# Row maxima taken over halves of the keys and 20 units ahead instead of 22, with the auxiliary PSUM bank's uses placed anew

## The chip, the cores and the metric

The kernel runs on one core of one Trainium2 chip. Its time is the device time of one execution in microseconds; where several executions were timed, their median is given. All matrix work runs on TensorE (PE), which reads SBUF and writes PSUM, eight banks of 512 fp32 values on each of 128 partitions. DVE is VectorE, ACT is ScalarE, POOL is GpSimd, SP is SyncE, which here only issues transfers (DMAs). Each engine runs its own list of instructions in order; semaphores order them against each other.

## The reference

One transformer layer on x of shape (4, 1024, 128), fp32: a layer norm, then latent attention and a mixture of experts on the same normalised rows, and both added to x.

```python
c_q, c_kv = xn @ W_DQ + b_DQ, xn @ W_DKV + b_DKV                  # 32 latent columns each
q = concat(c_q @ W_UQ + b_UQ, c_q @ W_QR + b_QR)                  # 8 heads, 128 + 32
k = concat(c_kv @ W_UK + b_UK, xn @ W_KR + b_KR)                  # k_r is shared by the heads
o = softmax(q @ k.T / sqrt(160)) @ (c_kv @ W_UV + b_UV)           # 4 batches x 8 heads, 1024 x 1024 scores
attn = o @ W_O + b_O
top_w, top_idx = top_k(xn @ gate_w, 2); top_w = softmax(top_w)    # 4096 tokens, 8 experts
ffn = sum over the 2 chosen e of top_w * (gelu(xn @ w1[e] + b1[e]) @ w2[e] + b2[e])
out = x + attn + ffn
```

The inputs are drawn wide, so the softmax needs its row maxima subtracted.

## The kernel before

**Attention.** The latents are 32 columns, and the products with W_UK and W_UV are folded into the query's weights and into one output matrix, so that a head's scores are products of small latents. Values are split in high and low parts (`k_lh`, `k_h1`, `q_hh`, `q_l1`), so that two matmuls in a faster fp32 form give a product of nearly full fp32 precision. The row maximum and the bias enter the scores as further rows of `q_l1`, so the maxima of a block of queries must be known before its scores are made. They are made approximately, by a separate pass over high parts (`maxima`).

**Blocks, units, slots.** A block is 512 queries of one batch by 4 heads; there are 16 (`NBLOCKS`). A block has 16 units: for the scores and exponentials a unit is 128 keys by 2 heads, 1024 columns; for the maxima it is 128 queries of one head by all 1024 keys. Slot u (0 to 255; block b = u // 16, position s = u % 16) makes the scores of unit u and the maxima of unit m = u + `LEAD`, with LEAD = 22. Slots -22 to -1 are the lead: they make maxima only, and beside the first eight of them (`beside`) the latents of all tokens are still being made.

TensorE's order in a slot (`slot`, line 1199): scores of the first half of the unit's columns (two matmuls, L1158 and L1159), then in an even slot the second half and then the maxima, in an odd slot the maxima and then the second half; then the auxiliary bank's use; and in an even slot the context matmuls of the two units before (L1172, eight). The maxima are two matmuls (L1195), one for each half of the keys, into the two banks of `mx`, or, for odd units of the lead from 9 on (`early_max`), into the second scores buffer `sc[1]`. DVE reduces both banks by one instruction (L986) into a column of `mcol`. The next unit's two maxima matmuls wait until this reduction is over.

**The auxiliary bank.** One bank, `aux`, serves everything else, one use at a time. `aux_in_slot` says which use falls in which position: `("query", b, h)` makes a block's query for one head (L1082), read by ACT (high part, L595) and then DVE (low part, L945, in the next slot behind its reduction); `("bias", b, 0)` (L1089) is read by ACT (L601) right behind its exponential; `("sums", b, 0)` are the softmax's sums (L1118); `("max", b, 0)` transposes `mcol` (L1093), DVE negates it into `mrow` (L953), and SP moves it into `q_l1` by four transfers (L333), which the block's first scores wait for; `("out", b, 0)` is the output projection (L1125), added by DVE (L968); `("counts", 0, 0)`, in slot 8, are the routing's running counts (L1099), copied out by DVE in slot 9 (L849, L850). `fill` (line 1129) waits until the use before has been read.

**DVE's order in a slot** (line 977): at s = 10 the reciprocals of the sums (L957); the reduction of unit m; reading the auxiliary use of the slot before; the rows of maxima, where the slot transposes them; and a step of the routing (`route`) in slots 0 to 2 and 9 to 19. A chain of short operations on 128 x 256 values, the routing finds each token's two experts and its place in the sorted list. From slot 21 on ACT and POOL send the rows to their places.

**ACT** makes the exponentials (L637) and copies; **POOL** adds up the probabilities over the keys (L472), scales the context by the reciprocals (`scale_context`, L479) and starts the indirect transfers. Its list has `scale_context(b - 1)` at s = 14.

**The experts** run between slots 127 and 128: 39 tiles of 256 sorted rows. They use the PSUM banks of scores and maxima, so the slots stop meanwhile. Behind the last slot come the last block's sums, its output projection and the stores.

Of the kernel before, what the change touches and what calls it, by code (L numbers as in the profile page):

```python
# [12 lines left out]
P = 128  # L13
# [23 lines left out]
LEAD = BLOCK + 6  # L37
# [37 lines left out]
def aux_in_slot(u):  # L75

    b, s = u // BLOCK, u % BLOCK
    use = {1: ("query", b + 1, 3), 3: ("sums", b - 1, 0), 5: ("bias", b + 1, 0), 7: ("query", b + 2, 0),
           10: ("max", b + 1, 0), 11: ("query", b + 2, 1), 13: ("out", b - 2, 0), 15: ("query", b + 2, 2)}.get(s)
    if u == 8:  # L80
        use = ("counts", 0, 0)
    if u == UNITS - 1:
        use = ("out", NBLOCKS - 2, 0)
    if u == EXPERTS_AT + 3:
        use = None
    return use if use and 0 <= use[1] < NBLOCKS else None
# [39 lines left out]
def moe_transformer_layer(nc, x, up, weights, wo, consts, w1, w2, out):  # L126
    with ExitStack() as ctx:
# [27 lines left out]
        mcol = sb("mcol", [P, 2, BLOCK])  # L155
# [134 lines left out]
        max_done = sem("max_done")  # L290
        maxT_ready = sem("maxT_ready")
# [136 lines left out]
        def _(pool):  # L428
# [9 lines left out]
            pool.wait_ge(prep_zeroed, 1)  # L438
            pool.memset(k_h1[KD:P, :].bitcast(FP32), 1.0).then_inc(ones_set, 1)
# [74 lines left out]
            for u in range(UNITS):  # L514
# [4 lines left out]
                if u >= BLOCK and u % BLOCK == 14:  # L519
                    scale_context(u // BLOCK - 1)  # L520
# [7 lines left out]
        def _(act):  # L528
# [22 lines left out]
            def beside(i):  # L551
# [7 lines left out]
                if i == 2:  # L559
                    deviations(3)  # L560

# [115 lines left out]
        def _(dve):  # L677
# [299 lines left out]
            def slot(u):  # L977
# [6 lines left out]
                if m < UNITS:  # L984
                    dve.wait_ge(max_ready, m + 1)
                    dve.reduce_max(mcol[:, m // BLOCK % 2, m % BLOCK:m % BLOCK + 1],  # L986
                                   sc[1] if early_max(m) else mx, AX.X).then_inc(max_done, 1)
# [11 lines left out]

            dve.wait_ge(rstd_ready, 2)  # L1000
# [27 lines left out]
        def _(pe):  # L1028
# [62 lines left out]
            def transpose_max(b):  # L1091
                pe.wait_ge(max_done, (b + 1) * BLOCK)
                pe.transpose(aux[0:BLOCK, 0:P], mcol[:, b % 2, :], ident).then_inc(maxT_ready, 1)  # L1093
# [51 lines left out]
            def scores(u, i):  # L1145
# [6 lines left out]
                if u == 1:  # L1152
                    pe.wait_ge(max_done, LEAD)
# [9 lines left out]
            def add_context(u):  # L1163
# [5 lines left out]
                if b == NBLOCKS - 1 and kt == added(b):  # L1169
                    pe.wait_ge(max_done, UNITS)  # L1170
# [11 lines left out]
            def maxima(m):  # L1182
# [7 lines left out]
                if earlier:  # L1190
                    pe.wait_ge(max_done, earlier[-1] + 1)
                place = sc[1] if early_max(m) else mx
                at, q, tile = block_of(b)[0] * S, ring(b, h), slice(t * P, (t + 1) * P)
                for c in range(NC):
                    last = pe.matmul(place[:, c * QC:(c + 1) * QC], q_hh[:, q, tile],  # L1195
                                     k_lh[:, at + c * QC:at + (c + 1) * QC], start=True, stop=True)
                last.then_inc(max_ready, 1)
# [54 lines left out]
            def experts():  # L1252

                add_context(EXPERTS_AT - 1)
                pe.wait_ge(max_done, EXPERTS_AT + LEAD)
# [123 lines left out]
```

## Time and profile before

| | us |
|---|---|
| median of 3 timed runs | 842.82 |
| lowest, highest | 841.72, 843.68 |
| profiled execution, its own time | 841.18 |
| its span, first to last instruction | 839.4 |
| PE busy | 793.7 (95%), 4284 matmuls |
| DVE busy | 541.7 (65%) |
| ACT busy | 404.1 (48%) |
| POOL busy | 587.6 (70%) |
| TensorE's mean granted clock | 0.984 of full speed |

Rough places in the span: latents and lead until 79 us; slots 0 to 127 from 79 to 393; experts from 393 to 544; slots 128 to 255 from 544 to 831; the rest is the last output. A busy share is an average over these stages, so it does not say which engine a stage waits for; the chain that ended last and the idle time in front of instructions do. Matmul durations overlap, as TensorE is pipelined: one of 512 columns is shown as 0.39 us in the timeline and takes 0.23 of the chain. In the timeline and the list of waits, "<-" names what ended the idle time.

### The profile page before, as it was taken

How to read it: one execution, taken by the hardware profiler on the slowest of the kernel's cores; microseconds unless marked ns; L12 is line 12 of the kernel's file. 1: busy time of each engine (PE TensorE's matmuls, PEld its weight loads, DVE VectorE, ACT ScalarE, POOL GpSimd, SP SyncE). 2: the span in 40 equal slices, each digit the busy share in tenths (PEclk: the TensorE clock that was granted, in tenths of full speed). 3: DMA queues.
4: the chain of work that ended last, by engine and by line, in shares of the span. 5: the costliest groups of instructions: out<-in, count | busy, mean ns of one | idle time of the engine just before them, and what ended most of it. 6: DMA issues, size and time to landing. Idle time of an engine off the chain costs nothing.

```text
span 839.4 us, 12468 instructions
## 1 busy us (share of the span) xinstructions
PE 793.7 (95%) x4284; PEld 488.3 (58%) x4284; DVE 541.7 (65%) x881; ACT 404.1 (48%) x606; POOL 587.6 (70%) x361
## 2 busy tenths in 40 slices
PE   6787879999999999999999999999999999999996
PEld 5554434555555555554889989855555555555543
DVE  5889687656565565655778877766566666656303
ACT  3452434555455555554434434445555555554552
POOL 2470553979999999994354555578879797796980
PEclk9897999999999999999999999999999999999999
DMA  9930000111111111113677777522202121000120
GB/s 249 182 101 2 1 1 7 40 43 46 43 52 53 43 49 40 49 30 105 166 205 216 214 212 215 161 39 58 39 5 40 27 40 27 14 6 10 40 62 28
DMA packets 62966, 62.10 MB, mean 74 GB/s; under 512 B 10551, under 2 KB 47287, under 8 KB 62871
## 3 DMA queue, kind: packets, MB, share of 16 engines
q1 hardware_dynamic: 48504, 43.54, 20.5%
q0 software_dynamic: 5696, 13.58, 6.3%
q10 hardware_dynamic: 8704, 4.20, 1.8%
q8 instruction: 35, 0.57, 0.3%
q14 instruction: 27, 0.22, 0.1%
HBM read 41.89 MB, written 18.88 MB: 72 GB/s over the span
## 4 chain that ended last, share of the span: by engine, by line
PE 82%; DVE 9%; DMA 4%; ACT 2%; issue 2%; SPq 1%; DVEq 0%; ACTq 0%
PE ps L1158 16%; PE ps L1172 15%; PE ps L1195 14%; PE ps L1159 13%; PE ps L1240 5%; PE ps L1118 5%; PE ps L1230 4%; DVE mcol L986 3%; DMA w_t<-w 2%; PE ps L1082 2%; PE ps L1125 1%; ACT probs L637 1%; PE ps L1050 1%; DMA xg<-x_sorted 1%; PE ps L1221 1%
## 5 line engine op out<-in xcount | busy, mean ns | idle before, releaser
L986 DVE TENSOR_REDUCE mcol<-ps 128x1 f32<-128x1024 f32 x256 | 313.0, 1224 | 200.8 <-PE ps L1195 200.3
L637 ACT ACTIVATE probs<-ps 128x1024 f32<-128x1024 f32 x256 | 260.1, 1024 | 266.8 <-PE ps L1159 263.7
L472 POOL TENSOR_TENSOR psum<-psum,probs 128x1024 f32<-128x1024 f32 x134 | 318.4, 2444 | 3.1 <-ACT probs L637 2.1
L1158 PE MATMUL ps<-q_hh,k_lh 128*128 128x512 f32 x512 | 220.3, 430 | 0.0
L1159 PE MATMUL ps<-q_l,k_h 67*128 67x512 f32 x512 | 204.6, 400 | 0.0
L1195 PE MATMUL ps<-k_lh,q_hh 128*128 128x512 f32 x512 | 170.7, 416 | 21.1 <-DVE mcol L986 17.2
L1158 PEld LDWEIGHTS ps<-q_hh,k_lh 128*128 128x128 f32 x512 | 97.4, 190 | 134.6 <-ACT probs L637 104.0
L472 POOL TENSOR_TENSOR psum<-probs 128x1024 f32<-128x1024 f32 x32 | 77.9, 2446 | 101.2 <-PE ps L1118 64.2
L1172 PE MATMUL ps<-probs,ckv 128*32 128x512 f32 x1024 | 136.4, 605 | 2.4 <-ACT probs L637 2.4
L497 POOL DMA_INDIRECT y_of_tokens<-y_out,dst_of x78 | 75.5, 968 | 85.0 <-DVE y_out L930 73.2
L1195 PEld LDWEIGHTS ps<-k_lh,q_hh 128*128 128x128 f32 x512 | 84.8, 195 | 70.6 <-issue 61.6
L1159 PEld LDWEIGHTS ps<-q_l,k_h 67*128 67x128 f32 x512 | 97.9, 191 | 15.7
L590 ACT ACTIVATE h_t<-ps,w_t 128x256 f32<-128x256 f32 x156 | 61.1, 475 | 83.6 <-PE ps L1230 81.4
L1240 PE MATMUL ps<-h_t,w_t 128*128 128x256 f32 x312 | 73.8, 380 | 0.0
L488 POOL DMA_INDIRECT x_sorted<-stage,slot_of x64 | 63.0, 984 | 12.8 <-issue 6.7
L1230 PE MATMUL ps<-xgT,w_hl 128*128 128x256 f32 x468 | 68.2, 295 | 0.7 <-DVE xgT L903 0.4
L1230 PEld LDWEIGHTS ps<-xgT,w_hl 128*128 128x128 f32 x468 | 60.4, 190 | 6.1 <-issue 4.5
L1240 PEld LDWEIGHTS ps<-h_t,w_t 128*128 128x128 f32 x312 | 56.3, 191 | 5.9
L1172 PEld LDWEIGHTS ps<-probs,ckv 128*32 128x32 f32 x1024 | 20.2, 108 | 48.7 <-issue 42.1
L595 ACT ACTIVATE q_hh<-ps 128x512 fp32r<-128x512 f32 x64 | 37.8, 591 | 12.1 <-PE ps L1082 12.0
L945 DVE TENSOR_TENSOR q_l<-ps,q_hh 64x512 fp32r<-64x512 f32 x64 | 43.0, 672 | 0.8 <-ACT q_hh L595 0.8
L451 POOL TENSOR_SCALAR xn<-acc,mv,rstd 128x128 f32<-128x128 f32 x20 | 15.7, 800 | 29.1 <-DVE rstd L709 29.1
(146 smaller groups left out, 577.4 us busy)
## 6 DMA issues: line engine op xcount, KB each, us to landing
w_t<-w SPq DMA_DIRECT2D x39, 258.5 KB, 2.8
w_t<-w SPq DMA_DIRECT2D x39, 256.0 KB, 3.1
x_sorted<-zero_row SPq DMA_DIRECT2D x1, 5070.0 KB, 33.3
xg<-x_sorted SPq DMA_DIRECT2D x39, 130.0 KB, 2.6
stage<-x_normalised ACTq DMA_DIRECT2D x32, 128.0 KB, 2.1
acc<-y_of_tokens POOLq DMA_DIRECT2D x8, 512.0 KB, 5.8
packed_w<-reciprocals SPq DMA_DIRECT2D x15, 256.0 KB
acc<-x SPq DMA_DIRECT2D x4, 512.0 KB, 7.0
```

The source lines that it names most:

```text
L472: pool.tensor_tensor(psum[:, pair, :], before, probs[:, u % PROBS, :], ALU.add).then_inc(pool_added, 1)
L488: pool.indirect_dma_start(out=xs_dram, out_offset=bass.IndirectOffsetOnAxis(ap=slot_of[:, k, t:t + 1], axis=0), in_=stage[:, t % STAGED, k ...
L497: pool.indirect_dma_start(out=y_dram, out_offset=bass.IndirectOffsetOnAxis(ap=dst_of[:, i % 4, a:a + 1], axis=0), in_=y_out[:, i % 4, a, : ...
L590: act.activation(h_t[:, i % 2, f * SLOTS:(f + 1) * SLOTS], ps[:, f * 512:f * 512 + SLOTS], ACT.Gelu, bias=w2_t[:, i % 3, FT * D + f:FT * D ...
L637: act.activation(probs[:, u % PROBS, :], sc[u % 2], ACT.Exp, scale=SCALE).then_inc(probs_ready, 1)
L986: dve.reduce_max(mcol[:, m // BLOCK % 2, m % BLOCK:m % BLOCK + 1], sc[1] if early_max(m) else mx, AX.X).then_inc(max_done, 1)
L1158: pe.matmul(sc[u % 2][:, here], k_lh[:, at:at + P], q_hh[:, q, :], start=True, stop=False)
L1159: last = pe.matmul(sc[u % 2][:, here], k_h1[0:QS, at:at + P], q_l1[0:QS, q, :], start=False, stop=True)
L1172: last = pe.matmul(cx[h * DC:(h + 1) * DC, :], ckv[:, block_of(b)[0] * KT + kt, :], probs[:, (u - 1 + h // 2) % PROBS, h % 2 * QC:(h % 2 + ...
L1195: last = pe.matmul(place[:, c * QC:(c + 1) * QC], q_hh[:, q, tile], k_lh[:, at + c * QC:at + (c + 1) * QC], start=True, stop=True)
L1230: last = pe.matmul(ps[:, f * 512:f * 512 + SLOTS], w1_hl[:, i % 2, w, f * P:(f + 1) * P], xgT[:, i % 2, v, :], start=(w == v), stop=(w == 1))
L1240: last = pe.matmul(mx[:, 512:512 + SLOTS], w2_t[:, i % 3, f * P:(f + 1) * P], h_t[:, i % 2, f * SLOTS:(f + 1) * SLOTS], start=(f == 0), st ...
```

## The change

The two maxima matmuls of a unit each get their own increment of `max_ready`, DVE reduces each half by itself into `mcol[..., c]`, and the next unit's matmul of a half waits for the reduction of that half alone. This holds for units from 20 on; units of the lead are still reduced by one instruction, which counts for two on both semaphores and leaves the second column at the value that POOL wrote at the start, -3.0e38. When a block's 16 units are reduced, a further small DVE instruction joins the halves into `mbest`, which TensorE transposes in place of `mcol`. LEAD goes from 22 to 20.

The auxiliary uses move: the query of head 0 from position 7 to 9, head 1 from 11 to 13, head 2 from 15 to 1 and head 3 from 1 to 5 of the next block; bias from 5 to 7; maxima from 10 to 12; the output projection from 13 to 15. The last block has a list of its own. `scale_context` moves with them. ACT computes one exponential of a spare value in slot -1.

```diff
-LEAD = BLOCK + 6
+LEAD = BLOCK + 4
...
-    use = {1: ("query", b + 1, 3), 3: ("sums", b - 1, 0), 5: ("bias", b + 1, 0), 7: ("query", b + 2, 0),
-           10: ("max", b + 1, 0), 11: ("query", b + 2, 1), 13: ("out", b - 2, 0), 15: ("query", b + 2, 2)}.get(s)
+    use = {1: ("query", b + 1, 2), 3: ("sums", b - 1, 0), 5: ("query", b + 1, 3), 7: ("bias", b + 1, 0),
+           9: ("query", b + 2, 0), 12: ("max", b + 1, 0), 13: ("query", b + 2, 1), 15: ("out", b - 2, 0)}.get(s)
+    if b == NBLOCKS - 1:
+        use = {3: ("sums", b - 1, 0), 9: ("out", b - 2, 0), 15: ("out", b - 1, 0)}.get(s)
...
-    if u == UNITS - 1:
-        use = ("out", NBLOCKS - 2, 0)
...
-        mcol = sb("mcol", [P, 2, BLOCK])
+        mcol = sb("mcol", [P, 2, BLOCK, NC])
+        mbest = sb("mbest", [P, BLOCK])
...
+            pool.memset(mcol[:, :, :, :], -3.0e38).then_inc(lowest_set, 1)
+            pool.wait_ge(lowest_set, 1)
...
-                if u >= BLOCK and u % BLOCK == 14:
-                    scale_context(u // BLOCK - 1)
+                if u >= 2 * BLOCK and u % BLOCK == 1:
+                    scale_context(u // BLOCK - 2)
+                if u == UNITS - 2:
+                    scale_context(NBLOCKS - 2)
...
+                if i == LEAD - 1:
+                    act.activation(spare[:, 1:2], spare[:, 0:1], ACT.Exp)
...
-                    dve.wait_ge(max_ready, m + 1)
-                    dve.reduce_max(mcol[:, m // BLOCK % 2, m % BLOCK:m % BLOCK + 1],
-                                   sc[1] if early_max(m) else mx, AX.X).then_inc(max_done, 1)
+                    into = mcol[:, m // BLOCK % 2, m % BLOCK, :]
+                    if m < LEAD:
+                        dve.wait_ge(max_ready, NC * (m + 1))
+                        dve.reduce_max(into[:, 0:1], sc[1] if early_max(m) else mx, AX.X).then_inc(max_done, NC)
+                    else:
+                        for c in range(NC):
+                            dve.wait_ge(max_ready, NC * m + c + 1)
+                            dve.reduce_max(into[:, c:c + 1], mx[:, c * QC:(c + 1) * QC], AX.X).then_inc(max_done, 1)
+                    if m % BLOCK == BLOCK - 1:
+                        dve.wait_ge(max_done, NC * (m + 1))
+                        dve.reduce_max(mbest[:, :], mcol[:, m // BLOCK % 2, :, :], AX.X).then_inc(max_joined, 1)
...
-                pe.wait_ge(max_done, (b + 1) * BLOCK)
-                pe.transpose(aux[0:BLOCK, 0:P], mcol[:, b % 2, :], ident).then_inc(maxT_ready, 1)
+                pe.wait_ge(max_joined, b + 1)
+                pe.transpose(aux[0:BLOCK, 0:P], mbest[:, :], ident).then_inc(maxT_ready, 1)
...
-                if earlier:
-                    pe.wait_ge(max_done, earlier[-1] + 1)
...
                 for c in range(NC):
+                    if earlier and (c == 0 or m >= LEAD):
+                        n = earlier[-1]
+                        pe.wait_ge(max_done, NC * n + (c + 1 if n >= LEAD else NC))
                     last = pe.matmul(place[:, c * QC:(c + 1) * QC], q_hh[:, q, tile],
                                      k_lh[:, at + c * QC:at + (c + 1) * QC], start=True, stop=True)
-                last.then_inc(max_ready, 1)
+                    if m >= LEAD:
+                        last.then_inc(max_ready, 1)
+                if m < LEAD:
+                    last.then_inc(max_ready, NC)
```

Three more waits on `max_done` (the scores of slot 1, the last block's context, the entry of the experts) count in halves.

## Rows read from the trace of the kernel before

**Rows 1.** Busy time of each engine in three stretches, with the granted clock.

```profile
60.00:80.00 20.00, 14.97 (x36) 8.24 (x37) 18.23 (x18) 2.75 (x5) 0.00 (x0) 0.71 0.01 1
80.00:100.00 20.00, 14.81 (x57) 8.78 (x56) 15.91 (x24) 7.55 (x10) 7.17 (x3) 0.86 0.00 0
...
249.10:286.50 37.40, 37.39 (x200) 20.34 (x199) 22.90 (x24) 19.82 (x28) 35.23 (x23) 1.00 0.15 45
```

**Rows 2.** List of waits: waiter, releaser, us in total, times, longest.

```profile
PE ps L1195 <- DVE mcol L986: 17.2, 17, 2.5
```

**Rows 3.** Costliest groups by form, DVE alone.

```profile
L986 DVE TENSOR_REDUCE mcol<-ps 128x1 f32<-128x1024 f32 x256 | 313.0, 1224 | 200.8 <-PE ps L1195 200.3
L945 DVE TENSOR_TENSOR q_l<-ps,q_hh 64x512 fp32r<-64x512 f32 x64 | 43.0, 672 | 0.8 <-ACT q_hh L595 0.8
...
L921 DVE TENSOR_SCALAR yT<-ps,w_t 128x256 f32<-128x256 f32 x39 | 18.9, 485 | 19.1 <-PE ps L1240 18.9
```

**Rows 4.** Chain that ended last (start, us, what), block 2, slots 9 to 14.

```profile
189.53 0.23 PE ps L1159
...
190.00 0.24 PE ps L1159
...
190.71 0.70 PE ps L1195 x2
...
195.28 0.49 PE ps L1195 x2
...
197.42 0.47 PE ps L1195 x2
...
198.35 0.89 PE ps L1125 x8
```

**Rows 5.** Timeline of slot 5 of block 2: weight loads and matmuls.

```profile
180.06 0.32 PEld L1195 LDWEIGHTS ps<-k_lh,q_hh 128*128 128x128 f32 x2 [0.15 <-issue]
180.18 0.63 PE L1195 MATMUL ps<-k_lh,q_hh 128*128 128x512 f32 x2
```

**Rows 6.** Timeline of the lead's end and slots 0 to 3.

```profile
73.21 2.46 SPq L333 DMA_DIRECT2D q_l<-mrow  x4
...
76.66 3.47 DVE L986 TENSOR_REDUCE mcol<-ps 128x1 f32<-128x1024 f32 x3
...
79.63 1.28 ACT L637 ACT_TABLE_LOAD   x1
...
80.05 0.18 DVE L833 COPY tags<-packed_c 128x64 f32<-128x64 f32 x1
...
80.92 1.02 ACT L637 ACTIVATE probs<-ps 128x1024 f32<-128x1024 f32 x1
...
90.88 1.22 DVE L986 TENSOR_REDUCE mcol<-ps 128x1 f32<-128x1024 f32 x1
...
92.24 1.02 PE L1195 MATMUL ps<-k_lh,q_hh 128*128 128x512 f32 x2 [2.53 <-DVE mcol L986]
```

**Rows 7.** Timeline of slots 8 and 9, PE and DVE.

```profile
106.74 0.70 PE L1099 MATMUL ps<-w_t,packed_c 128*128 128x256 f32 x2 [1.91 <-DVE q_l L945]
...
110.04 1.23 DVE L986 TENSOR_REDUCE mcol<-ps 128x1 f32<-128x1024 f32 x1 [3.35 <-PE ps L1195]
...
111.63 0.42 DVE L850 COPY w_t<-ps 128x256 f32<-128x256 f32 x1
```

**Rows 8.** Timeline of DVE alone, slots 10 to 17.

```profile
112.22 1.23 DVE L986 TENSOR_REDUCE mcol<-ps 128x1 f32<-128x1024 f32 x1 [0.17 <-PE ps L1195]
...
116.43 1.23 DVE L986 TENSOR_REDUCE mcol<-ps 128x1 f32<-128x1024 f32 x1
...
132.91 1.23 DVE L986 TENSOR_REDUCE mcol<-ps 128x1 f32<-128x1024 f32 x1
```

**Rows 9.** Timeline at the end of slot 127, ahead of the experts.

```profile
391.37 1.06 PE L1172 MATMUL ps<-probs,ckv 128*32 128x512 f32 x8 [0.88 <-ACT probs L637]
```

**Rows 10.** Timeline of slot 250, with no maxima left.

```profile
815.52 1.06 PE L1172 MATMUL ps<-probs,ckv 128*32 128x512 f32 x8 [0.18 <-ACT probs L637]
```

More of the change, by code:

```diff
@@ L290, in moe_transformer_layer @@
         max_done = sem("max_done")
+        max_joined = sem("max_joined")
+        lowest_set = sem("lowest_set")
         maxT_ready = sem("maxT_ready")
@@ L998, in slot @@
                     route(u - 5)
+            dve.wait_ge(lowest_set, 1)
             dve.wait_ge(rstd_ready, 2)
@@ L1152, in scores @@
                 if u == 1:
-                    pe.wait_ge(max_done, LEAD)
+                    pe.wait_ge(max_done, NC * LEAD)
                 if u >= 2:
@@ L1169, in add_context @@
                 if b == NBLOCKS - 1 and kt == added(b):
-                    pe.wait_ge(max_done, UNITS)
+                    pe.wait_ge(max_done, NC * UNITS)
                 for h in range(GROUP):
@@ L1254, in experts @@
                 add_context(EXPERTS_AT - 1)
-                pe.wait_ge(max_done, EXPERTS_AT + LEAD)
+                pe.wait_ge(max_done, NC * (EXPERTS_AT + LEAD))
                 slots_in(0)
```

## The prediction

> **What bounds the kernel now.** Read the busy table first. In a full block (249 to 286 us) TensorE is busy for 37.39 of 37.40 us at full clock, with DVE at 22.9 and GpSimd at 35.2; in 60 to 80 us it is the other way round: DVE 18.23 of 20, TensorE 14.97 and that at a mean clock of 0.71 [rows 1]. So there are two regimes. In the lead (slots -22 to -1) and in the slots that carry the routing, the reductions and routing steps on DVE set the pace; from slot 20 on TensorE does, except for the experts, which this change hardly touches. The list of waits says how often TensorE waits for a reduction: 17.2 us in 17 long waits [rows 2]. The chain of a steady block shows a smaller kind: a pair of maxima matmuls takes 0.47 us, but 0.70 in slot 10 [rows 4]. Such 0.70 pieces stand in the chain 16 times between 136 and 785 us, leaving out the first two pairs behind the experts: slot 10 of blocks 1 to 13, and three more behind odd slots that use no auxiliary bank. Their cause is the spacing: from the end of an odd slot's maxima to the next slot's there are six matmuls of 0.235, 1.41 us (seven with an auxiliary use), against one reduction of 1.22 [rows 3] and its hand-over on both sides. The other even slots take 0.48 to 0.49.
>
> **1. Maxima by halves, steady state.** A half costs DVE one instruction over 512 elements. No such row exists; two forms from the same bank kind bound it: L945, 512 columns, 672 ns, and the line through L986 (1024, 1224 ns) and L921 (256, 485 ns), which gives 1224 - 512 x 0.962 = 731 ns [rows 3]. I take 0.69. Three reductions queued back to back took 3.47 us, 1.12 apart after the first [rows 6], so each costs 0.08 to 0.10 less in a queue: two halves cost 1.20 to 1.30 where one whole cost 1.14, I take +0.09 per unit. Per block that is 1.4 us on a DVE that has 14 us to spare: hidden. In return the first half is read 0.23 us earlier, and the next unit's first matmul needs the first half only, out some 0.6 us sooner than the whole was. The second needs the second half, which ends about 1.1 us behind its unit's last matmul, against 1.26 before, and is itself due 0.23 later. The 16 pieces of 0.70 fall to 0.47: 16 x 0.23 = 3.7 us. The 0.01 to 0.02 in the other even slots, seven a block over 13 blocks, come to 0.9 to 1.8; I take 0.6, since the new wait may keep part. Together 4.3 us. What is late next in these slots is the weight load behind the second half, by some 0.1 to 0.2 us of margin.
>
> **2. The added wait and increment on TensorE.** The 236 units behind the lead get one wait more between the two matmuls and one increment more. In slot 5 of block 2 the first load of a pair began 0.15 us after the loader fell idle, yet its matmul followed 0.12 after it and the pair took its usual time [rows 5]. A matmul with an increment (189.53) and one without (190.00) both take 0.23 to 0.24 [rows 4]. So I take nothing. Upper bound: if the second load is put off by 0.11 and its whole 0.19 is then exposed, 0.30 against 0.234 is 0.066 per unit, 15.6 us in all. Lower bound zero.
>
> By the Trainium skill, TensorE: Matmul & The Clock Gate, section "The cost: per-tile semaphore tail", each further increment serializes at 26.3 ns; 236 of them would be 6.2 us by its figure, and the sum would come out near zero. The two matmuls just named do not show such a step.
>
> **3. The lead, 20 instead of 22 units.** Counted by unit the order of auxiliary uses in the lead is nearly unchanged, so DVE reaches unit 19 at the same moment, and the slots with scores begin two units earlier. Units 19 to 21 are the three reductions from 76.66, and routing starts at 80.05 [rows 6]; without the last two it starts at 76.66 + 1.23 = 77.89, 2.16 us sooner. From there to the end of slot 2's reduction (90.88 + 1.22) DVE is busy throughout. The later place of head 2's query takes one low part, 0.60, out of that stretch; three split reductions add 0.27. DVE gains 2.5 us there. TensorE's pair at 92.24 then runs its first half under DVE's second, 0.42 at the half clock it has there: 2.9 us gained at slot 3. The scores of slot 0 need the rows of maxima, whose four transfers are issued from 73.21 over 2.46 us [rows 6]; should they land as late as 78, the routing step that DVE then runs ahead of its next reduction still covers it.
>
> **4. Auxiliary uses placed anew.** Before, the counts of slot 8 waited 1.91 us for DVE to read slot 7's query [rows 7]. Slot 7 now holds the bias, which ACT alone reads right behind its exponential: about 0.1 is left, +1.8 us. But slot 9 now holds a query that needs the bank the counts are in, and DVE copies them only behind slot 9's reduction. Before, from the end of that copy (111.63 + 0.42) to slot 11's reduction (116.43) passed 4.38 us, 2.9 of it routing, which began when slot 10's reduction (112.22, 1.14 in a queue) and 0.2 for the rows of maxima were over [rows 7, 8]. Now between them stand the query and five matmuls (6 x 0.235 = 1.4) plus 0.35 of hand-over, a reduction of 1.2, the query's low part 0.6 and the same 2.9 of routing: 6.4 us. That loses 2.05. From 116.43 to the end of slot 17's reduction (132.91 + 1.23) DVE has no gap worth naming [rows 8]: seven split reductions add 0.6, the join of the halves 0.2 and the rows of maxima, moved here, 0.2; one low part fewer takes off 0.6 and the overlapped first half 0.24. That loses 0.2. In steady blocks the join (16 pairs, one of some 0.2 us) is due at slot 12; DVE is done with it some 1.5 us behind slot 11's maxima, TensorE comes after 1.88: hidden. The rows of maxima leave at slot 12 instead of 10, four slots (9 us) ahead of their use, for transfers issued within 2.5. SyncE has bias, sums and reciprocals ahead of it in the same order as before. GpSimd's context scaling moves from slot 14 to slot 1, where that engine waits for the sums anyway; its ACT and SyncE waiters come many slots later.
>
> **5. The edge of the experts.** In slot 127 TensorE stood 0.88 us before the context matmuls, waiting for an exponential, behind a query of 0.23 [rows 9]. The output projection (eight small matmuls, 0.89 [rows 4]) now stands there instead, and fills 0.66 more of the hole: +0.66.
>
> **6. The end.** Two more units' maxima fall beside scores: 4 x 0.235 = 0.94 of TensorE. Without maxima the pair of slots waited 0.18 for the exponential [rows 10], which one pair fewer now does: 0.76 lost. The last block's projections at slots 9 and 15 instead of 13 and 15 take the same work.
>
> **7. The table load.** The load for the exponential ran from 79.63 to 80.91, and the first exponential began at 80.92 [rows 6]: it was started ahead of its input, not behind it, and scores were ready only just before. One activation of 0.2 us more on an idle ACT: zero gained, 0.2 at most.
>
> Sum: 4.3 + 0 + 2.9 + 1.8 - 2.05 - 0.2 + 0.66 - 0.76 = 6.6 us. Against the profiled execution (841.18, span 839.4) that is 834.6 and a span of 832.8; its own time lies 1.6 below the median of the runs shown, and on that median of 842.82 it gives **836.2 us**.
>
> On the DVE side the Trainium skill, VectorE: DVE Perf Modes, section on the TRN2 errata, charges each instruction from PSUM a fixed 120 cycles; by its figure a half takes 0.66 us and a split unit 0.13 more, 30 us of DVE over the kernel. The trace's 200 us of idle time ahead of L986 swallow that; only in the ten split units of steps 3 and 4 would it show, 0.4 us beyond my sum.
>
> **Rivals.**
> - The stall moves instead of going: the second half ends as late as the whole did, and the pair again waits, at its second matmul or at slot 12. For it: the margin is under 0.2 us and the half's length is not measured. Then 3.7 us stay: 839.9.
> - The routing stretch gives nothing: slot 9's new wait costs more than the counts' old one, because DVE's routing operations, whose lengths I took over unchanged, meet GpSimd's additions at other moments; it eats steps 3 and 4 whole (2.45 us): 838.6.
> - The other side: the wait between the halves delays every second matmul. Place: L1195 in all 236 units; price 0.066 each, 15.6 us, net of the gains 9.0 slower: 851.8. It turns the result slower from 6.6 / 236 = 0.028 us per unit. Against it: rows 5, where a load as late cost nothing. A price of 0.02 to 0.035 would be no change, near 842.4.
> - Better than forecast: with a shorter stop in slot 3 the clock stays up. 80 to 100 us ran at 0.86, which is 5.6 us at the half level and worth up to 2.8 [rows 1]: 833.5.
>
> **How the numbers follow.** Forecast (4.5 to 8.5 us gained, 834.3 to 838.3) 0.52; stall stays 0.16; routing gives nothing 0.12; clock or full even-slot gain 0.08; price near 0.03, no change, 0.05; slower 0.07. About 0.2%, 1.7 us, is what a measurement can tell: within it fall the no-change case and a bit of rivals one and two together. Faster 0.85, same 0.08, slower 0.07. The range 832.8 to 841.0 leaves out the no-change and slower cases and the tail below.
>
> **What would show it.** Step 1: no 0.70 pieces of the maxima's matmuls in steady blocks, and a full block of 37.1 instead of 37.4 us. Step 2: pairs of 0.47 in odd slots. Step 3: the first exponential near 78 us. Step 4: counts without their wait, a wait of about 1.7 for slot 9's query. Step 5: TensorE's hole ahead of the experts at 0.2. It is wrong if pairs of maxima take 0.50 or more everywhere, if the join is what the transposition waits for, or if slot 20 is not reached some 2.5 us earlier.

## The result and the profile after

| us | before | after |
|---|---|---|
| median (lowest to highest) | 839.01 (835.05 to 844.34), 13 runs | 833.42 (831.60 to 834.74), 13 runs |
| profiled execution, own time | 841.18 | 833.01 |
| its span | 839.4 | 831.2 |
| PE, DVE, ACT, POOL busy | 793.7, 541.7, 404.1, 587.6 | 790.9, 558.6, 404.8, 587.6 |
| mean granted clock | 0.984 | 0.980 |

The ratio is 0.9919, with a 95% interval of 0.9897 to 0.9941: the change gains 0.8%, some 6.8 us by the ratio and 5.6 by the medians. The three runs of before that the prediction started from lay high: over 13 runs its median is 839.01 and not 842.82. The spans of the two profiled executions differ by 8.2 us, which is more than the change is worth, as the ledger shows.

**The ledger.** Every execution has 256 exponentials, one a slot, so their starts cut the span into stages. The rows are the kernels before and after, each profiled twice, and variants that the next section describes. "Experts" is from the first tile's GELU to the last one's; from there to slot 128 pass 3.87 to 3.89 in every row, which is left out. All in us.

```
                 start to  slot 24  112 to  116 to 127 to         slot 128 144 to 224 to 255 to
                  slot 24   to 112     116     127 experts experts  to 144     224    255    end
before             150.23   204.15   10.85   25.07    7.59  143.17  36.10  182.77  63.81  11.77
before, again      147.16   204.11   10.83   25.06    7.59  141.37  37.61  182.62  63.78  11.76
after              146.75   201.80   12.41   24.11    9.68  139.65  34.87  181.13  64.65  12.27
after, again       143.75   201.80   12.40   24.11   11.51  139.31   34.89  181.13  64.67  12.27
halves_only        152.17   202.05   12.05   24.79    7.60  139.97  35.10  181.07  63.50  12.06
placement_only     144.01   203.83   11.16   24.40    9.78  141.91  35.85  182.68  64.96  12.27
one_gate           147.10   202.17   12.11   24.17    9.74  140.73  35.31  181.40  64.73  12.27
early_prefetch     146.73   201.80   12.35   24.12    7.58  140.54   34.90  181.13  64.67  12.27
```

Read it by columns. From slot 24 on, most stages repeat to some hundredths of a us with the code unchanged, and 144 to 224 of before to 0.2, so that a difference of 0.3 means something there. Three columns repeat less well: the start; the experts, which take 139.3 to 143.2 in 13 profiles of code that is the same there; and the stage right behind them, 128 to 144, with 37.61 in before again against 36.10. The first profile of before has the 143.2; 3.5 of the 8.2 us between the two spans are that.

The profile after, first the busy table. Its columns are window, length, then busy time and instructions of PE, PEld, DVE, ACT and POOL, then granted clock, DMA share and GB/s; 237.28 is slot 64, 274.37 slot 80.

```profile
60.00:80.00 20.00, 16.23 (x34) 8.41 (x33) 17.93 (x22) 4.44 (x7) 0.00 (x0) 0.51 0.01 2
80.00:100.00 20.00, 16.74 (x67) 8.48 (x66) 15.94 (x27) 7.47 (x10) 9.45 (x4) 0.89 0.00 0
237.28:274.37 37.09, 37.09 (x199) 21.23 (x198) 24.10 (x40) 19.92 (x28) 34.68 (x22) 1.00 0.15 47
```

A full block takes 37.09 where it took 37.40 [rows 1]. TensorE is still busy throughout, DVE has 1.2 us more to do, and GpSimd has 34.7 of a block that became shorter: 2.4 us to spare. The list of waits and the costliest groups, which answer to [rows 2, 3]:

```profile
PE ps L1215 <- DVE mcol L1002: 5.4, 7, 2.5
PE ps L1215 <- DVE mcol L998: 3.9, 3, 2.6
L1002 DVE TENSOR_REDUCE mcol<-ps 128x1 f32<-128x512 f32 x472 | 303.9, 686 | 175.5 <-PE ps L1215 175.0
```

A half takes 686 ns. L998 is the lead's reduction by one instruction, which in before stood in the same line as all others; with it TensorE's long waits for a reduction fell from 17.2 us to 5.4 + 3.9 = 9.3. The chain in block 2, slots 10 to 14 (start, us, what), against [rows 4]:

```profile
186.90 0.47 PE ps L1215 x2
...
189.04 0.47 PE ps L1215 x2
...
190.91 0.47 PE ps L1215 x2
191.38 0.11 PE ps L1112
...
195.26 0.47 PE ps L1215 x2
```

Every pair of maxima matmuls takes 0.47, also in slot 10 (186.90) and slot 12 (190.91), and the join's transposition (L1112) has no wait ahead of it. The timeline of the lead's end, against [rows 6] (start, us, engine, line, operation, and in brackets the idle time before with what ended it):

```profile
73.48 2.66 SPq L337 DMA_DIRECT2D q_l<-mrow  x4
...
74.95 1.28 ACT L570 ACT_TABLE_LOAD   x1
...
77.34 0.76 PE L1177 MATMUL ps<-q_hh,k_lh 128*128 128x512 f32 x1 [1.08 <-DMA q_l<-mrow]
...
78.13 0.18 DVE L843 COPY tags<-packed_c 128x64 f32<-128x64 f32 x1
...
79.42 1.02 ACT L647 ACTIVATE probs<-ps 128x1024 f32<-128x1024 f32 x1 [2.97 <-PE ps L1178]
```

The routing starts 1.92 us sooner (78.13 against 80.05), but slot 0's exponential only 1.50 sooner, since its scores waited 1.08 for the rows of maxima. TensorE around slot 9, against [rows 7]:

```profile
102.38 0.70 PE L1118 MATMUL ps<-w_t,packed_c 128*128 128x256 f32 x2
...
107.58 0.49 PE L1101 MATMUL ps<-xq,wq_abs 128*128 128x512 f32 x1 [1.46 <-DVE w_t L860]
```

The counts don't wait any more, and the query of slot 9 waits for the counts' copy. DVE around slots 9 to 12, against [rows 8]:

```profile
107.11 0.42 DVE L860 COPY w_t<-ps 128x256 f32<-128x256 f32 x1
...
111.15 1.43 DVE L864 TENSOR_SCALAR ctxn<-tags 128x32 f32<-128x32 f32 x1
...
113.23 1.29 DVE L1002 TENSOR_REDUCE mcol<-ps 128x1 f32<-128x512 f32 x2
114.55 0.19 DVE L1005 TENSOR_REDUCE mbest<-mcol 128x16 f32<-128x32 f32 x1
114.65 1.20 DVE L869 TENSOR_TENSOR w_t<-w_t 128x256 f32<-128x256 f32 x1
```

And TensorE at the entry of the experts, where [rows 9] stood:

```profile
386.14 1.07 PE L1191 MATMUL ps<-probs,ckv 128*32 128x512 f32 x8 [0.22 <-ACT probs L647]
389.25 0.41 PE L1244 MATMUL ps<-packed_w,xg 128*128 128x128 f32 x2 [2.04 <-DMA xg<-x_sorted]
```

The hole ahead of the context matmuls shrank from 0.88 to 0.22, and right behind it a wait of 2.04 us stands that before did not have.

### The profile page after: what moved, and what is told of

Same layout as the page of the kernel before. It is cut to its first block, busy times and chain, and to the rows that moved or that the text cites. A ratio compares the mean times of both kernels' runs of the same rounds, so it can differ in the third digit from the quotient of the medians.

```text
span 831.2 us, 12743 instructions
## 1 busy us (share of the span) xinstructions
PE 790.9 (95%) x4284; PEld 501.4 (60%) x4284; DVE 558.6 (67%) x1133; ACT 404.8 (49%) x607; POOL 587.6 (71%) x362
## 4 chain that ended last, share of the span: by engine, by line
PE 86%; DVE 7%; DMA 2%; ACT 2%; issue 2%; SPq 1%; DVEq 0%; ACTq 0%
PE ps L1177 16%; PE ps L1191 15%; PE ps L1215 14%; PE ps L1178 13%; PE ps L1263 7%; PE ps L1253 6%; PE ps L1137 5%; PE ps L1101 2%; DVE mcol L1002 2%; PE ps L1144 1%; DVE mcol L998 1%; PE ps L1069 1%; PE ps L1244 1%; PE ps L1272 1%; ACT probs L647 1%
## 5 line engine op out<-in xcount | busy, mean ns | idle before, releaser
L1002 DVE TENSOR_REDUCE mcol<-ps 128x1 f32<-128x512 f32 x472 | 303.9, 686 | 175.5 <-PE ps L1215 175.0
L1215 PEld LDWEIGHTS ps<-k_lh,q_hh 128*128 128x128 f32 x512 | 98.7, 196 | 48.4 <-issue 20.4
```

The costliest lines, as they stand in the source:

```text
L1002: dve.reduce_max(into[:, c:c + 1], mx[:, c * QC:(c + 1) * QC], AX.X).then_inc(max_done, 1)
```

## The experiments

Times are medians where several runs were made, and ratios are to the kernel before on the same chip, with their 95% intervals.

**The halves and the placement, each alone.** halves_only is the kernel after with these lines as before, and so the last block's list and GpSimd's context scaling:

```diff
-LEAD = BLOCK + 4
+LEAD = BLOCK + 6
...
-    use = {1: ("query", b + 1, 2), 3: ("sums", b - 1, 0), 5: ("query", b + 1, 3), 7: ("bias", b + 1, 0),
-           9: ("query", b + 2, 0), 12: ("max", b + 1, 0), 13: ("query", b + 2, 1), 15: ("out", b - 2, 0)}.get(s)
+    use = {1: ("query", b + 1, 3), 3: ("sums", b - 1, 0), 5: ("bias", b + 1, 0), 7: ("query", b + 2, 0),
+           10: ("max", b + 1, 0), 11: ("query", b + 2, 1), 13: ("out", b - 2, 0), 15: ("query", b + 2, 2)}.get(s)
```

> The maxima by halves, the second wait and the join as in the changed kernel, but 22 units ahead and with the auxiliary uses of before. Theory A (the steady gain comes from the halves, and GpSimd takes back the part made before the experts): the pairs of 0.70 us at slot 10 disappear, a block of slots 128 to 240 is 0.33 us shorter than before (2.0 to 2.6 us over these blocks), while the first expert tile starts at most 0.5 us earlier than before although TensorE reaches slot 112 some 2 us earlier; total 2 to 4 us below before. Rival B (the steady gain comes from where the uses are placed): blocks as long as before, total within 1 us of before. Rival C (GpSimd takes nothing back): the first expert tile starts 2 us or more earlier.

placement_only is the kernel before with the same lines the other way round.

> The kernel before with 20 units ahead and the auxiliary uses (and the context scaling) placed as in the changed kernel, but maxima reduced by one instruction. Theory A: slot 24 is reached 3.0 to 3.5 us earlier than before, as in the changed kernel; the pair of 0.70 us moves from slot 10 to slot 12, so blocks keep their length; the first expert tile starts about 3 us earlier, since GpSimd starts 3 us earlier; two units of maxima more at the end take back 0.8; total 2 to 3 us below before. Rival B: the 0.70 pairs are gone, and blocks are 0.3 us shorter.

halves_only took 834.29, ratio 0.9958 (0.9930 to 0.9986); placement_only 836.19, ratio 0.9967 (0.9949 to 0.9985). Each gains, by about half of the whole, and the two together come near the change's ratio of 0.9919: 0.9958 x 0.9967 = 0.9925. The ledger tells them apart by place. From 144 to 224, five full blocks, the halves alone give 182.77 - 181.07 = 1.70 and the placement 0.09: the stall at slot 10 is cured by the halves, not by the lead or the places. In placement_only it is still there, and has moved to slot 12 with the transposition:

```profile
188.74 0.70 PE ps L1197 x2
189.44 0.11 PE ps L1095
```

The entry of the experts is the reverse: 7.60 with the halves and 9.78 with the placement. And the stage 112 to 116 lengthens by 1.20 with halves alone, by 0.31 with the placement alone, by 1.56 with both. The lead of 20 units and the new places were not tried apart from each other.

**One wait in place of two.** DVE reduces by halves as in after, but TensorE waits for both at its first matmul:

```diff
-                    if earlier and (c == 0 or m >= LEAD):
+                    if earlier and c == 0:
-                        pe.wait_ge(max_done, NC * n + (c + 1 if n >= LEAD else NC))
+                        pe.wait_ge(max_done, NC * (n + 1))
```

> The changed kernel, but the first maxima matmul of a unit waits for both halves of the unit before, and the second has no wait: halves on DVE alone. Theory A: slot 12's pair is 0.47 to 0.70, since the second half ends at nearly the time at which the whole reduction ended (it starts 0.2 us sooner and takes 0.1 more): between 0 and 0.23 us per block lost against the changed kernel. If the wait between the two matmuls has a price (the slower rival of the prediction), pairs in odd slots are shorter here than in the changed kernel by that price; theory A expects both at 0.47. Total within 3 us of the changed kernel, not faster.

835.67, ratio 0.9963 (0.9940 to 0.9986). Five blocks take 181.40, between 182.77 and 181.13. So of the 0.33 us that a block gains, 0.27 come with the halves on DVE and their two increments, and 0.05 with the separate waits; only slot 12's pair is longer, 0.54 against 0.47. With 16 waits a block fewer the block is not shorter, and the pairs of the other slots take 0.47 with and without the wait: the added wait costs nothing that the chain shows.

**Fewer additions on GpSimd.** Is it GpSimd that lengthens 112 to 116? Here the sixth key tile's probabilities of the blocks before the experts are left out of the sums on GpSimd and so out of the softmax's denominator; a floor keeps it above zero.

```diff
-    return 1 <= u % BLOCK // 2 < added(u // BLOCK)
+    return 1 <= u % BLOCK // 2 < added(u // BLOCK) - (u < EXPERTS_AT)
+                link(dve.tensor_scalar(sums[:, :], sums[:, :], 1.0e-6, None, ALU.max))
```

> The changed kernel, with GpSimd's two additions of the sixth key tile left out in blocks 0 to 7 (their probabilities are missing from the softmax's sums; a small floor on DVE keeps the reciprocals finite). That takes 4.9 us from each block's 35 us of GpSimd and nothing from TensorE. Theory A (GpSimd's sending of the rows bounds the entry of the experts): no wait of slots 113 to 115 for GpSimd (1.6 us in the changed kernel), and the first expert matmuls no longer wait 2.0 us for the rows; the first tile's first activation comes 2.5 to 3.7 us earlier than in the changed kernel (394.75). Rival: the rows come late for reasons of the transfers or of SyncE's list; then the wait for the rows stays at about 2 us behind a TensorE that is 1.6 us earlier.

916.0 us, 83 slower than after, in one run, which neither theory had. The floor, one small operation on DVE, was the cause: without it, in the next run, the time is gone. First GpSimd, then DVE, in the same stretch of the second half:

```profile
619.03 14.15 POOL L478 TENSOR_TENSOR psum<-psum,probs 128x1024 f32<-128x1024 f32 x6
...
624.33 8.90 DVE L967 TENSOR_SCALAR sums<-sums 128x16 f32<-128x16 f32 x1
```

DVE's operation on 16 columns starts while six additions run back to back, and ends (633.23) with the last of them (633.18). That is not so each time, as the next expectation has it: the 15 floors took 0.16 to 10.08 us, 5.91 in the mean. The run says nothing on the question; in the next the floor is added by ACT, `bias=1.0e-6` in its copy of the sums, and the rest is the same.

> The run after_less_pool again, with its floor moved: ACT adds 1e-6 while it copies the sums. There the floor was a DVE operation on 128 x 16 values in SBUF, and it took 8.9 us each time behind GpSimd's additions. GpSimd's two additions of the sixth key tile are left out in blocks 0 to 7 as before. Theory A (GpSimd bounds the entry of the experts): slots 113 to 115 wait for GpSimd no more (1.6 us in the changed kernel), the first expert matmuls do not wait 2.0 us for the rows, and from slot 24 to the first tile's first activation pass some 2.5 to 3.7 us less than in the changed kernel (248.0). Rival (transfers or SyncE's list are late by themselves): the wait for the rows stays near 2 us or grows.

828.41 us, one run. The stage 112 to 116 fell to 11.14, 1.27 of the 1.56 that after had lost there against before. The start took 141.31, the shortest of all. But the entry of the experts still took 11.13, with a wait of 1.81 for the sorted rows: that is not GpSimd's additions.

**Unchanged twins and the load.** The kernel before, once more:

> The kernel before, unchanged, for a second profile of it. It measures what differs between two executions of one kernel: the experts took 143.2 us from the first to the last tile in the first profile, 139.7 in the changed kernel's, 140.0, 141.9 and 140.7 in three others. If the 143.2 belongs to the kernel it comes again; if it is chance, 140 to 142 are likely. The steady blocks should be 36.55 us and the pairs of 0.70 at slot 10, as before. The lead may differ by 1 to 2 us, with other places of the half clock.

837.57 us, span 835.8. The kernel after, once more:

> The changed kernel unchanged, for a second profile. From slot 24 on the ledger should repeat within 0.2 us up to the experts (slot 24 to first tile 248.0), and from slot 136 to 240 (232.7); the experts may differ by up to 3 us and slot 24 itself by up to 3 us, with the number of DVE operations held up behind GpSimd (4.0 us of excess in the first profile) and the place of the half clock.

831.51 us, span 829.7. The two give the "again" rows of the ledger, with 3 us of difference in the start on either side and 2 in the entry of the experts of after. The kernel after without the spare activation (`act.activation(spare[:, 1:2], spare[:, 0:1], ACT.Exp)` at the lead's last slot taken out):

> The changed kernel without the spare exponential in slot -1. Theory: the table load stands ahead of the first exponential's wait anyway, as in the kernel before, and is over before the first scores: the first exponential starts within 0.1 us of the end of its scores, as in the changed kernel. Rival: it starts 1.3 us later.

833.33 us, span 831.5. ACT alone in that kernel:

```profile
75.16 0.60 ACT L603 ACTIVATE q_hh<-ps 128x512 fp32r<-128x512 f32 x1 [6.11 <-PE ps L1099]
75.78 1.28 ACT L645 ACT_TABLE_LOAD   x1
80.26 1.02 ACT L645 ACTIVATE probs<-ps 128x1024 f32<-128x1024 f32 x1 [3.20 <-PE ps L1176]
```

The load runs right behind the last query's copy in any case, and is over 3.2 us ahead of the first exponential. The spare activation brings nothing here.

**The routing five slots earlier.** If the start is limited by where the routing meets the other work, moving it should matter. The counts at slot 3 and `route(u)` in slots 4 to 14; and, in the second kernel, the sending of the rows from slot 18 instead of 24 as well.

```diff
-    if u == 8:
+    if u == 3:
-                if 9 <= u < 20:
-                    route(u - 5)
+                if 4 <= u < 15:
+                    route(u)
```

> The changed kernel with the routing's counts in slot 3 instead of 8 and the routing's later steps in slots 4 to 14 instead of 9 to 19. Slot 9's query then finds the bank free (1.5 us of wait in the changed kernel), and DVE, idle for 6 us over slots 3 to 8, works on the routing there. Theory: slot 24 is reached 3 to 6 us earlier than in the changed kernel; GpSimd starts as much earlier, so it stays gained at the experts; total 3 to 5 us below the changed kernel. Rival: DVE meets more of GpSimd's additions in slots 4 to 8 and the gain is under 1.5 us.

> As early_routing, and the rows are sent from slot 18 on instead of 24, at the same rate, so GpSimd has sent the last at slot 114 instead of 120. Theory A (GpSimd's sending bounds the experts' entry): the 2 us of wait for the rows ahead of the experts go, and some or all of slots 113 to 115; 1.5 to 3 us below early_routing. Rival: the sending does not bound it, within 0.5 us of early_routing.

839.75, ratio 1.0009 (0.9982 to 1.0036), and 843.23, ratio 1.0055 (1.0037 to 1.0073): the gain is gone, though the same operations are done. Slot 24 came at 153.70 and 152.56 instead of about 146, where 3 to 6 us sooner than in after was expected. In DVE's timeline of the first of them:

```profile
97.14 2.35 DVE L866 TENSOR_TENSOR tags<-tags 128x32 f32<-128x32 f32 x1
...
103.93 1.43 DVE L827 COPY w_t<-w_t 128x16 f32<-128x16 f32 x1
...
105.40 2.52 DVE L828 TENSOR_TENSOR w_t<-w_t 128x240 f32<-128x240 f32 x1
...
112.86 2.27 DVE L881 CAST ctxn<-ctxn 128x8 int32<-128x8 f32 x1
115.16 2.28 DVE L882 TENSOR_SCALAR ctxn<-ctxn 128x8 int32<-128x8 int32 x1
```

Eight short operations were held in the routing, 13.8 us over their usual 0.2 to 0.5; in after three, by 4.3 us, in after again two, by 2.1, and in after_less_pool2 none. With the rows sent earlier, 24 to 112 rose from 201.80 to 204.20, 112 to 116 stayed at 12.48, and TensorE still waited 2.05 for the sorted rows at the entry.

**SyncE's list ahead of the experts.** In after, the experts' first sorted rows are issued late, behind the rows of maxima and three weight loads. The three loads depend on none of the maxima and can stand ahead of their block on SyncE:

```diff
+                if b == EXPERTS_AT // BLOCK - 1:
+                    sp.wait_ge(routed, 1)
+                    load_w1(0)
+                    load_w2(0)
+                    load_w1(1)
-            sp.wait_ge(routed, 1)
-            load_w1(0)
-            load_w2(0)
-            load_w1(1)
```

> The changed kernel, but SyncE issues the first experts' three weight loads ahead of block 7's transfers instead of behind them (they sat behind the rows of maxima, which the change moves from slot 122 to 124). Theory D (SyncE's list bounds the entry of the experts): the sorted rows' first load is issued about 2.5 to 4 us earlier, right behind the rows of maxima, the first expert matmul's wait of 2.0 us goes, and from slot 127's exponential to the first tile's first activation pass about 7.6 us as in the kernel before, instead of 9.7; total 2 us below the changed kernel. Rival (GpSimd's last sending bounds it): the load stays where it is.

The same move in the kernel before:

> The same move of the three loads in the kernel before. Theory D: there the rows of maxima leave at slot 122 and the sorted rows have landed before TensorE asks, so from slot 127's exponential to the first tile's first activation pass 7.6 us as without it: no gain. If it gains over 0.5 us, the list bounds that kernel too.

In after it gives 829.84 (827.18 to 832.99, six runs), ratio to before 0.9891 (0.9852 to 0.9930), and the entry falls from 9.68 (11.51 in after again) to 7.58, what before has. In before it gives 841.19 in one run, and an entry of 7.59 as without it. SyncE's queue in before,

```profile
379.87 2.44 SPq L333 DMA_DIRECT2D q_l<-mrow  x4
...
386.47 0.81 SPq L355 DMA_DIRECT2D xg<-x_sorted  x2
```

in after,

```profile
379.39 2.44 SPq L337 DMA_DIRECT2D q_l<-mrow  x4
383.19 0.37 SPq L346 DMA_DIRECT2D w_t<-w  x1
384.35 0.35 SPq L353 DMA_DIRECT2D w_t<-w  x1
385.46 0.34 SPq L346 DMA_DIRECT2D w_t<-w  x1
385.99 1.31 SPq L359 DMA_DIRECT2D xg<-x_sorted  x2
```

and in early_prefetch:

```profile
379.33 2.46 SPq L337 DMA_DIRECT2D q_l<-mrow  x4
381.97 0.80 SPq L359 DMA_DIRECT2D xg<-x_sorted  x2
```

From the rows of maxima to the sorted rows pass 6.60 us in before and after alike, and 2.64 with the loads moved. TensorE in before came to its first expert matmul at 392.37, 5.9 after the issue, and in after at 387.21, 1.2 after it, and then waited until 389.25; so the rows take some 3.3 us from the issue, and before had 2.6 of slack. The move of the rows of maxima by two slots used it up by itself: from their issue to TensorE's arrival passed 12.50 in before and 7.82 in after, 4.68 less, which is two slots, and 4.68 - 2.64 is the wait of 2.04. So the loss is shown to be SyncE's list, and early_prefetch has a lower median than both kernels. Its ratio and the change's overlap in their intervals, so that this time alone doesn't prove the last 2 us; the entry does.

## Why the prediction was right or wrong

The forecast was 6.6 us gained; by the ratio it was 6.8 (5.0 to 8.6), by the medians 5.6. The forecast time of 836.2 is 2.8 above the median that was measured. Three parts of the prediction failed: the base on which the sum was put (3.8 us too high), step 4's sentence on SyncE (a wait of 2.0 us taken at nothing), and "from slot 20 on TensorE does" (1.6 us for GpSimd, also at nothing). That the forecast gain comes so near is in part luck: these losses cancel against gains that were larger than forecast in steps 1, 3 and 4. Without the experts' own stage the stages of the two profiles add up to 4.7 us gained, and to 5.4 with the mean starts of step 4 below.

- **The base, which put the time off.** The sum was put on 842.82, the median of three runs; over 13 runs it is 839.01. These 3.8 us put the forecast time too high, and a gain smaller by 1.0 (5.6 against 6.6, by the medians) left 2.8 of them. The three runs and the profiled execution, with the slowest experts' stage of all, lay on one side.
- **Step 1, halves in steady state (forecast 4.3).** The mechanism held: 0.70 to 0.47, the half at 0.686 against 0.69 taken, the join hidden, a block of 37.09 against 37.1. The size was too small. A block gains 0.33, 0.23 of it the stall and 0.09 the other even slots, for which 0.05 was taken. Two places had more: slots 24 to 32 gained 0.74, and slots 128 to 144 1.23, 0.74 of it in the first pairs behind the experts, which the count of 16 had left out. From slot 24 to 112 and from 116 to 127, and from 128 to 224, TensorE gained 2.35 + 0.96 + 1.23 + 1.64 = 6.2, where steps 1 and 5 had 4.96.
- **Step 2, the added wait (forecast 0).** Right: one_gate shows it for the wait, and pairs of 0.47 before and after show it for wait and increment together. The Trainium skill, TensorE: Matmul & The Clock Gate, section "The cost: per-tile semaphore tail", has 26.3 ns for each further increment in the tail behind several small tiles; taken over to these matmuls, an estimate, that would have made 6.2 us. The pairs do not agree with such a step here.
- **Step 3, the lead (forecast 2.9).** At slot 3 the profiles show 3.09, slot 2's reduction ended 2.1 us sooner against 2.5 forecast. "The first exponential near 78 us" missed: it came at 79.42, as the transfers of the rows of maxima landed only at 77.3. The clock gave nothing: its mean was 0.51 and 0.89 in 60 to 80 and 80 to 100 us, against 0.71 and 0.86 before.
- **Step 4, the auxiliary bank (forecast -0.45).** The wait of the counts went, and slot 9's query waited 1.46, where 1.7 was forecast. From the counts' copy to slot 11's reduction passed 5.70 (107.53 to 113.23) instead of the 6.4 forecast and 4.38 before: a loss of 1.3 and not 2.05. The difference lies in a row that was misread: the "2.9 of routing" hold an operation of 1.96 us (114.44 in before) that takes 0.19 when GpSimd does not hold it, and one of 0.46 for 0.16; in after another one was held, 1.43 for 0.16. Without what the holding adds, the two times are 2.31 and 4.43, a loss of 2.1, as the sum had it. From there to the end of slot 17's reduction it was 17.79 against 17.71, 0.1 lost, 0.2 forecast. By slot 24 the profiles differ by 3.5, and by 4.2 in the mean of three executions of before's code (150.23, 147.16, 153.80) and four of after's (146.75, 143.75, 147.55, 146.73); forecast for steps 3 and 4 together 2.45. Before's vary by 6.6 us and after's by 3.8, so the size is not settled better than that. The lengths of routing operations "taken over unchanged", which the second rival named, are what varies.
- **Step 4's sentence on SyncE, a step that failed.** "SyncE has bias, sums and reciprocals ahead of it in the same order as before" looks only at what stands ahead of the rows of maxima. Two slots later, they push back what stands behind: the experts' loads. In before that list had 2.6 us of slack; the moved rows alone used it up (halves_only, with the rows at slot 10, keeps the entry of 7.60), and TensorE stopped for 2.04 us. In after again it stopped for 2.25, and here the granted clock fell behind the stop, so that the entry lost 3.9 against before. The six us behind the stop, of after and then of after again, columns as in the busy table:

```profile
389.20:395.20 6.00, 5.95 (x52) 2.57 (x52) 3.00 (x6) 1.04 (x3) 0.00 (x0) 1.00 0.36 103
```

```profile
386.40:392.40 6.00, 5.95 (x42) 1.62 (x42) 3.00 (x6) 0.00 (x0) 0.00 (x0) 0.72 0.23 58
```

  Nine of the profiles have such a stop, of 1.8 to 2.3 us. In five the clock stayed up, and the entry took 9.57 to 9.87; in four it was 0.72 to 0.74 over the next 6 us, and the entry took 11.1 to 11.5. At the first expert tile's GELU, 394.75, nothing of after's gain was left against before again, which reached it at 394.74.
- **"From slot 20 on TensorE does", another that failed.** In slots 112 to 116 GpSimd sets the pace, where the sending of the rows stands among its additions, and the sums of block 6 need the last of them. The chain of after has the line for it (in the chain, "issue" is time with no wait that the profile can name):

```profile
355.80 1.21 issue
357.00 2.78 PE ps L1137 x24
```

  and GpSimd's own timeline there:

```profile
354.52 2.38 POOL L478 TENSOR_TENSOR psum<-psum,probs 128x1024 f32<-128x1024 f32 x1
357.07 0.98 POOL L494 DMA_INDIRECT x_sorted<-stage,slot_of  x1 [0.17 <-issue]
```

  The last addition ends at 356.90, TensorE's sums start at 357.00. In before the same place looked so, first GpSimd, then the chain:

```profile
358.31 2.39 POOL L472 TENSOR_TENSOR psum<-psum,probs 128x1024 f32<-128x1024 f32 x1
...
361.35 2.71 PE ps L1118 x24
```

  There the addition was over some 0.6 us ahead of the sums. The traces show how this slack went. From the last addition's end to the sums passed, in blocks 2 to 7, 7.4, 3.4, 2.4, 2.6, 1.6 and 0.6 us in before, and 6.8, 3.1, 1.7, 1.6, 0.2 and 0.1 in after: GpSimd falls behind block by block in both, and sooner where TensorE's blocks are shorter. The 1.56 us lost are gone, but for 0.3, with the sixth tile's additions. halves_only, with the shorter blocks, has most of them (+1.20), placement_only 0.31. [Rows 1] had GpSimd at 35.23 of 37.40, so it was next in line.
- **Step 5, the edge of the experts (forecast 0.66).** Right in itself, 0.88 to 0.22. But the wait that came next, of 2.04, was not looked for.
- **Step 6, the end (forecast -0.76).** -0.84 from 224 to 255, and a further 0.5 behind it. The last output's matmuls, of after and then of before:

```profile
825.23 1.19 PE L1327 MATMUL ps<-wvo,ctxn 128*128 128x128 f32 x4 [2.43 <-DVE ctxn L1038]
827.25 1.22 PE L1327 MATMUL ps<-wvo,ctxn 128*128 128x128 f32 x4 [0.84 <-DVE ctxn L1038]
```

```profile
833.90 0.68 PE L1304 MATMUL ps<-wvo,ctxn 128*128 128x128 f32 x4 [2.43 <-DVE ctxn L1019]
835.93 0.71 PE L1304 MATMUL ps<-wvo,ctxn 128*128 128x128 f32 x4 [1.35 <-DVE ctxn L1019]
```

  The granted clock from 825 us on is 0.52 in after, the lower level, and the four matmuls take 1.19 and 1.22; in before they take 0.68 and 0.71. The waits ahead of the first are equal; before keeps its clock until they are over. Why it falls sooner in after, with the last block's projection at another place, was not tried.
- **Step 7, the table load (forecast 0).** Right, shown by no_table.

Of the rivals, "the stall moves" fell with the chain, "slower" with one_gate. "The routing gives nothing" did not come about, but early_routing shows its mechanism to be real and more than large enough: with the routing at other slots the whole start's gain was lost. "The clock stays up" did not happen.

## What to carry to other kernels

When a step moves on an engine's list, ask of every queue that it passes not only what is ahead of it but what is queued behind it, and how much slack that has once the rest gets faster. The engine with a few per cent to spare per block is the next bound of a gain that adds up block by block; look for the slots where it has other work as well. Halving a reduction to release a double-used buffer sooner paid off at one wait and one instruction more, because the reducing engine had idle time. An absolute time wants more than three runs under it; and the length of an operation in a row can hold the time that another engine kept it waiting.

## What the runs showed of the hardware

**DVE is held by GpSimd, at times over several instructions.** Short DVE operations on SBUF values, of 0.2 to 0.4 us, took up to 2.62 when a GpSimd addition (2.4 us) was under way, and in after_less_pool the one on 16 columns took 8.90 us: three additions behind the one under way began without a gap, and it was let through only when the last was over. In early_routing, where two additions run back to back from 102.97 to 107.65, L827 (103.93, 1.43 us) was let through between them, and the next operation, L828, was held by the second. What decides between the two was not tried. In after the routing's L824 took 2.62 from 85.64 on, an addition having begun at 85.56; in its repetition the same line took 0.42, with the addition 1.2 us behind it. Reductions out of PSUM were never held: 686 and 1224 ns throughout. The Trainium skill, SBUF — State Buffer, section "Who interferes with whom", says that the two share a pair of ports under an exclusive lock, that whoever issues first has it for the whole instruction while the other fully blocks, and that reductions never contend. The trace agrees for a single addition and for the reductions. By this rule the operation of 8.90 us would have waited for one addition of 2.4; the measurement says otherwise.

**A start that varies by 4 to 7 us with the same code.** Slot 24 came at 147.2, 150.2 and 153.8 in before, and at 143.8 to 147.6 in after. The one execution without held operations, after_less_pool2, was the earliest at 141.3. Three held operations account for 4.7 us in the first profile of before (2.38, 1.96 and 1.38 where 0.42, 0.19 and 0.42 are usual); the granted clock of the lead varies too, and how the two share the rest was not separated.
